# The attention and route pipelines of a transformer kernel, with all turns written out instead of a loop over eight of them

## The chip, the cores and the metric

The kernel runs on one core of a Trainium2 chip. A core has five engines that run their own streams of instructions and meet through semaphores: TensorE (PE, with its weight loads as PEld), VectorE (DVE), ScalarE (ACT), GpSimd (POOL) and SyncE (SP, which here only issues transfers). The metric is the time of one execution on the device in microseconds (us); lower is better.

## What is computed

The input `x` has 16 sequences of 256 tokens with 128 features, in f32. Two layers are applied, each as half a feed-forward part, an attention part, and the other half of the feed-forward part, with the same weights for both halves:

```
x = x + 0.5 * L0_ffn(layernorm(x))     # attention with biases, 16 heads, then 1 expert of 8 (argmax), relu
x = x + L0_attn(layernorm(x))          # causal attention with position slopes
x = x + 0.5 * L0_ffn(layernorm(x))
x = x + 0.5 * L1_ffn(layernorm(x))     # 2 experts of 8 (softmax gates), silu, plus a shared expert
x = x + L1_attn(layernorm(x))          # attention in a band of 64 keys around the query
x = x + 0.5 * L1_ffn(layernorm(x))
```

The first kind of feed-forward part holds a full attention of its own ahead of its experts. All heads have 8 features.

## The kernel before, in words

The kernel is a chain of ten stages ("phases"), with a barrier of all engines between them: loading; full attention with routing to one expert; experts; causal attention; full attention; experts; a route phase (layer norm and routing to two experts); experts; band attention with routing; experts; and a last phase that adds the experts' rows. `attention_phase` builds all four attention phases (kinds full, causal, full, band), `route_phase` the route phase and `moe_phase` the expert phases.

An attention phase treats one sequence (256 rows, two tiles of 128) per turn, as a software pipeline. In turn `i` the engines work on several sequences at once: the layer norm of sequence `i`, queries, keys and values of `i-1`, the first scores and their maxima of `i-3`, the second scores and exponentials of `i-4` and `i-5`, the output of `i-5`, the routing of `i-6` and the scatter of rows of `i-7`. A turn of the tensor and vector engines has 16 steps `s`. Buffers are kept for four sequences (`DEEP`), so the buffer of a turn is `i % 4`. Each engine has a function `body(i, r)` for one turn; the order of work in it is written by hand, and `run_pipeline` (line 233) strings the turns together. An attention phase has 23 turns (0 to 22), the route phase 19.

`run_pipeline` as it is called here (`lead` is 8) writes turns 0 to 7 out, runs turns 8 to 15 as a loop on each engine with two passes of four turns, and writes the turns from 16 on out. In the written turns `i` is a number: wait values, addresses and the stages that a turn has are all constants. In the loop `i` is a register of the engine: the values that waits compare with and the addresses are worked out by register instructions. There is one more difference. In the loop, and only there, `stand_apart` puts an instruction of its own behind a wait, one that increments a semaphore nobody waits for:

```python
def stand_apart(eng, count, b):
    if not isinstance(b, int):
        eng.sem_inc(count.passed, 1)
```

It is called by GpSimd after nearly all of its waits (lines 345 to 682, 814, 819) and by VectorE at lines 373, 384, 389, 498 and 999.

The steps that the rows below touch are: line 842 (ScalarE takes the turned row maxima, once a turn from turn 4 on), line 949 (VectorE writes the maxima as bf16, at the start of its turn; in the band kind line 945 precedes it), line 1013 (VectorE's maxima of the first scores), line 1024 (the tensor engine's scores), line 500 (VectorE's last statistics for the routing, at the end of its turn), lines 511 and 515 (GpSimd turns them into a reciprocal root), lines 348 and 353 (GpSimd copies the row numbers of a sequence and gathers its expert rows), lines 379 and 382 (VectorE adds the gathered rows), line 965 (VectorE adds the bias to the values). In the route phase lines 411 and 412 are the layer norm's reciprocal root, once a turn from turn 1 on, and lines 680 and 685 copy the slots of a sequence and scatter its rows.

The expert phases have a loop of their own (line 1331), which the change does not touch.

Of the kernel before, what the change touches and what calls it, by code (L numbers as in the profile page):

```python
# [31 lines left out]
SEQS, SEQ, D = 16, 256, 128  # L32
# [24 lines left out]
DEEP = 4  # L57
# [174 lines left out]

def run_pipeline(eng, body, last, lead=4):

    for i in range(lead):
        body(i, i % DEEP)
    with eng.Fori(0, (SEQS - lead) // DEEP) as turn:
        for j in range(DEEP):
            body(turn * DEEP + (lead + j), (lead + j) % DEEP)
    for i in range(SEQS, last + 1):  # L240
        body(i, i % DEEP)


# [457 lines left out]
def attention_phase(nc, c, t, n, kind, terms, layer):  # L701
# [5 lines left out]
    with ExitStack() as ctx:  # L707
# [48 lines left out]
        def _(sp):  # L756
# [9 lines left out]
            def body(i, r):  # L766
# [30 lines left out]
                if rt and rt.layer:  # L797
                    rt.scatter_shared(nc, sp, i - 6, (r - 6) % DEEP)

            run_pipeline(sp, body, SEQS + 6, LEAD)  # L800
            for b in range(SEQS - DEEP, SEQS):
                sp.wait_ge(*operands_in.at(b, b % DEEP, 0))
# [4 lines left out]
        @block.gpsimd  # L807
        def _(pool):
            def body(i, r):
                f.gather(nc, pool, i, r)  # L810
                if live(i - 1):

                    pool.wait_ge(qk_taken.sem, qk_taken.after(i - 1))
                    stand_apart(pool, qk_taken, i - 1)
                    split.begin()
                    split.step(nc.gpsimd.tensor_tensor(rest[:, 0, :, :], qk[:, :, :], part[:, 0, :, :], ALU.subtract))
                    split.step(nc.gpsimd.tensor_tensor(part[:, 1, :, :], qk[:, :, :], part[:, 0, :, :], ALU.subtract))
                    pool.wait_ge(split.sem, split.so_far(i - 1))
                    stand_apart(pool, split, i - 1)
                    split.step(nc.gpsimd.tensor_tensor(part[:, 2, :, :], rest[:, 0, :, :], part[:, 1, :, :],  # L820
                                                       ALU.subtract))
                    split.end()
                f.rsqrt(nc, pool, i)
                if rt:
                    rt.scatter(nc, pool, i - 7, (r - 7) % DEEP)
                f.add_bo(nc, pool, i)
                if rt:
                    rt.rsqrt(nc, pool, i - 5)

            run_pipeline(pool, body, SEQS + 6, LEAD)  # L830
            if rt:
                pool.wait_ge(rt.scattered.sem, rt.scattered.after(SEQS - 1))

        @block.scalar
        def _(act):
            def body(i, r):
                for u in range(8):
# [51 lines left out]
                    if u == 7 and live(i):  # L889
# [6 lines left out]
                        ins.then_inc(nT_taken.sem, 1)  # L896

            run_pipeline(act, body, SEQS + 6, LEAD)

        @block.vector  # L900
# [843 lines left out]
```

## Time and profile before

| what | us |
|---|---|
| three runs: lowest, median, highest | 2930.55, 2938.67, 2939.19 |
| profiled execution: its own time | 2932.42 |
| its span, from the first to the last instruction | 2930.7 |
| tensor engine busy | 2127.8 (73% of the span) |
| VectorE, ScalarE, GpSimd busy | 1617.2, 944.5, 841.0 |
| mean granted tensor clock, as a share of full speed | 0.878 |

The phases can be told apart in the profile by their lines: line 1331 (the loop of the expert phases) runs from 466 to 538 us, from 1367 to 1438, from 1684 to 1986 and from 2522 to 2825; the branch of `run_pipeline`, line 237, runs at 236 to 322 us (first full phase), 757 to 849 (causal), 1137 to 1223 (second full), 1550 to 1610 (route) and 2263 to 2379 (band). Busy shares over the whole span mix phases with different limits, so rows of single turns say more than the table.

### The profile page before, as it was taken

What the parts mean: (1) busy time and instruction counts of PE and PEld (TensorE: products, weight loads), DVE (VectorE), ACT (ScalarE), POOL (GpSimd) and SP (SyncE); (2) the same over time, 40 slices, a digit from 0 to 9 for tenths busy, and PEclk for the clock granted to TensorE, in tenths of its full rate; (3) what the DMA queues carried; (4) which work ended last, traced back from release to release, by engine and by line L of the source; (5) the groups of instructions that cost most, each with busy time, mean ns of one, the idle gap of its engine ahead of it and who ended that gap; (6) DMA issues with size and microseconds to landing.
All of it is one profiled execution on the core that took longest, in us unless ns stands there. A gap on an engine that the chain in (4) does not pass through costs nothing. (4 is left out here: it accounts for less than half of the span.)

```text
span 2930.7 us, 58993 instructions
## 1 busy us (share of the span) xinstructions
PE 2127.8 (73%) x17926; PEld 1491.5 (51%) x17949; DVE 1617.2 (55%) x4901; ACT 944.5 (32%) x1692; POOL 841.0 (29%) x1157
## 2 busy tenths in 40 slices
PE   2788859569886688877721599994676785999970
PEld 1455536457674355544511366663565674666640
DVE  4688743256663688853354444443677775444443
ACT  1566533124443355642200122221333342222210
POOL 5344310233311344410066100003455543000016
PEclk9999979779998799988955799996888897999995
DMA  5121101222211221201132111112222220111113
GB/s 161 62 71 63 52 21 44 53 72 72 66 62 22 70 68 63 68 11 44 50 93 91 39 40 39 39 38 61 84 74 78 70 69 31 45 38 38 38 49 94
DMA packets 191865, 171.80 MB, mean 59 GB/s; under 512 B 24048, under 2 KB 168840, under 8 KB 191312
## 3 DMA queue, kind: packets, MB, share of 16 engines
q1 hardware_dynamic: 174256, 139.86, 15.5%
q0 software_dynamic: 13056, 27.29, 3.1%
q8 instruction: 111, 1.82, 0.3%
q10 hardware_dynamic: 4352, 2.10, 0.2%
q14 instruction: 90, 0.74, 0.1%
HBM read 103.32 MB, written 65.27 MB: 58 GB/s over the span
## 5 line engine op out<-in xcount | busy, mean ns | idle before, releaser
L1013 DVE TENSOR_REDUCE m<-ps 128x2 f32<-128x512 f32 (+2 forms) x1024 | 601.1, 604 | 263.5 <-PE ps L1027 174.7
L850 ACT ACTIVATE prob<-ps 128x1024 f32<-128x1024 f32 (+2 forms) x512 | 455.0, 889 | 558.3 <-PE ps L1027 349.1
L1519 PE MATMUL ps<-w,xT 128*128 x980 | 487.4, 614 | 53.1 <-issue 46.7
L1402 DVE COPY hidT<-ps 128x512 f32<-128x512 f32 x284 | 196.5, 692 | 459.9 <-PE ps L1534 459.7
L1024 PE MATMUL ps<-k,q 96*128 96x256 bf16 (+2 forms) x2048 | 390.0, 270 | 58.2 <-DVE m L1013 43.4
L1024 PE MATMUL ps<-q,k 110*128 110x256 bf16 (+2 forms) x2048 | 340.6, 264 | 49.0 <-DMA q<-mT 42.1
L1027 PE MATMUL ps<-mask,idb 128*128 128x128 bf16 (+1 forms) x2048 | 344.9, 236 | 0.0
L1544 PE MATMUL ps<-w,hidT 128*128 x2272 | 300.8, 276 | 2.6 <-DVE y L1409 2.3
L1425 ACT ACTIVATE sg<-ps 128x512 f32<-128x512 f32 x206 | 123.0, 597 | 541.9 <-PE ps L1519 541.9
L1544 PEld LDWEIGHTS ps<-w,hidT 128*128 128x128 f32 x2272 | 276.1, 192 | 3.8 <-issue 3.8
L1024 PEld LDWEIGHTS ps<-k,q 96*128 96x128 bf16 (+1 forms) x2048 | 199.7, 102 | 116.7 <-DVE m L1013 81.4
L1082 PE MATMUL ps<-prob,v 128*32 128x256 f32 (+4 forms) x4608 | 249.3, 341 | 6.7 <-ACT oT L858 4.8
L1519 PEld LDWEIGHTS ps<-w,xT 128*128 128x128 f32 x980 | 166.8, 194 | 171.9 <-issue 171.2
L1024 PEld LDWEIGHTS ps<-q,k 110*128 110x128 bf16 x2048 | 201.2, 102 | 100.7 <-DMA q<-mT 40.2
L685 POOL DMA_INDIRECT rows<-rows,s_idx x192 | 192.9, 1005 | 76.5 <-POOL s_idx L680 37.5
L1027 PEld LDWEIGHTS ps<-mask,idb 128*128 128x128 bf16 x2048 | 210.3, 103 | 6.9 <-issue 1.4
L348 POOL COPY y_idx<-posn 128x4 int32<-128x4 int32 (+1 forms) x48 | 8.8, 183 | 651.8 <-POOLq L292 640.4
L1534 PE MATMUL ps<-idf,hid 128*128 128x128 f32 x1136 | 171.6, 274 | 2.1 <-DVE hid L1413 2.0
L1581 POOL DMA_INDIRECT A<-outs,posn x64 | 60.6, 947 | 387.2 <-PEq L1561 368.0
L1534 PEld LDWEIGHTS ps<-idf,hid 128*128 128x128 f32 x1136 | 133.8, 142 | 68.5 <-issue 60.1
L1082 PEld LDWEIGHTS ps<-prob,v 128*32 128x32 f32 x4608 | 118.2, 112 | 87.3 <-issue 32.6
L1168 PE MATMUL ps<-idf,oT 128*128 128x128 f32 x512 | 89.8, 302 | 85.9 <-DVE v L965 48.9
(177 smaller groups left out, 2851.0 us busy)
## 6 DMA issues: line engine op xcount, KB each, us to landing
parts<-part SPq DMA_DIRECT2D x128, 192.0 KB, 2.3
x_in<-rows SPq DMA_DIRECT2D x284, 64.0 KB, 1.8
outs<-y SPq DMA_DIRECT2D x284, 64.0 KB, 1.5
q<-parts SPq DMA_DIRECT2D x128, 96.0 KB
k<-parts SPq DMA_DIRECT2D x128, 96.0 KB
q<-parts SPq DMA_DIRECT2D x128, 64.0 KB
k<-parts SPq DMA_DIRECT2D x128, 64.0 KB
w<-in_w SPq DMA_DIRECT2D x16, 432.0 KB, 3.8
```

Of the source, the lines that this page charges most:

```text
L685: nc.gpsimd.indirect_dma_start(out=c.rows[:, :], out_offset=bass.IndirectOffsetOnAxis(ap=self.idx[:, t, k:k + 1], axis=0), in_=self.rows[: ...
L850: nc.scalar.activation(prob[:, unit % 4, :, 0:kind.width], second_ps[unit % 2][:, :, 0:kind.width], ACT.Exp, scale=SCALE).then_inc(exp_don ...
L1013: ins = nc.vector.reduce_max(m[:, qt, :, u], first_ps[s % 2][:, 0:2 * count].rearrange("p (h k) -> p h k", h=2), AX)
L1024: nc_ins = nc.tensor.matmul(out, lhsT, rhs, start=True, stop=mask is None)
L1027: nc_ins = nc.tensor.matmul(out[:, at[0]:at[1]], c.idb[:, :], cols_, start=False, stop=True)
L1082: ins = nc.tensor.matmul(pv_ps[32 * g:32 * g + 32, to:to + count], c.v[:, rb, kt, 4 * j + g, :], prob[:, (2 * j + g // 2) % 4, g % 2, at:a ...
L1168: ins = nc.tensor.transpose(misc[:, j * P:(j + 1) * P], oT[:, j, qt * P:(qt + 1) * P], c.idf[:, :])
L1402: nc.vector.tensor_copy(hidT[:, k % 2, :], hT_ps[k % 2]).then_inc(h_taken.sem, 1)
L1425: ins = nc.scalar.activation(sg[:, (k + 1) % 2, :], up_ps[(k + 1) % 2][0], ACT.Silu)
L1519: ins = nc.tensor.matmul(up_ps[(k + 1) % 2][w], xT[:, (k + 1) % 2, :], c.w[:, bass.ds(e * stride + w * FF, FF)], start=True, stop=bool(layer))
L1534: ins = nc.tensor.transpose(hT_ps[k % 2][:, f * P:(f + 1) * P], hid[:, k % 2, f * P:(f + 1) * P], c.idf[:, :])
L1544: ins = nc.tensor.matmul(y_ps[:, 0:D], hidT[:, (k - 1) % 2, f * P:(f + 1) * P], c.w[:, bass.ds(e * stride + (ups * FF + f * D), D)], start ...
```

## The change

`run_pipeline` writes out all turns from 0 to the last, for every engine, in all four attention phases and in the route phase. `i` is then a number in every turn, so that nothing is computed in registers there and `stand_apart` adds nothing. The order of the work in a turn, the buffers, the waits between engines and the transfers are as before. The parameter `lead` has no effect any more.

```diff
 def run_pipeline(eng, body, last, lead=4):
 
-    for i in range(lead):
-        body(i, i % DEEP)
-    with eng.Fori(0, (SEQS - lead) // DEEP) as turn:
-        for j in range(DEEP):
-            body(turn * DEEP + (lead + j), (lead + j) % DEEP)
-    for i in range(SEQS, last + 1):
+    for i in range(last + 1):
         body(i, i % DEEP)
```

## Rows read from the trace of the kernel before

**Rows 1.** Busy time by stretch: full, causal, route turn; us, then engines, clock, DMA

```profile
265.00:284.60 19.60, 17.10 (x165) 11.07 (x165) 16.72 (x53) 12.15 (x18) 9.84 (x16) 1.00 0.19 64
712.00:731.30 19.30, 17.11 (x218) 13.50 (x218) 12.74 (x32) 9.64 (x16) 6.59 (x8) 1.00 0.21 68
1578.30:1589.40 11.10, 2.01 (x11) 1.43 (x11) 5.87 (x39) 0.60 (x2) 7.33 (x10) 0.50 0.27 87
```

**Rows 2.** Line 237: branches; count, shortest/median/longest in ns, first and last start

```profile
L237 PEldq COMPARE_BRANCH  x10: 76/146/4178, 237.5 to 2377.2; - x10
L237 DVEq COMPARE_BRANCH  x10: 50/60/78, 238.6 to 2378.3; - x10
```

**Rows 3.** Line 90, the increments of stand_apart on GpSimd, same columns

```profile
L90 POOLq EVENT_SEMAPHORE  x496: 17/17/17, 163.2 to 2379.0; - x166
```

**Rows 4.** Timeline behind the branch, first full phase; start, length, [idle before it]

```profile
241.65 0.18 DVE L949 CAST mb<-m 128x32 bf16<-128x32 f32 x1 [2.58 <-issue]
```

**Rows 5.** Timeline behind the tensor engine's branch, causal and band phase

```profile
770.42 0.39 PE L1024 MATMUL ps<-q,k 110*128 110x256 bf16 x1 [2.64 <-issue]
...
2270.95 0.32 PE L1024 MATMUL ps<-q,k 110*128 110x160 bf16 x1 [3.84 <-issue]
```

**Rows 6.** Line 842 in stretches: full (three), second full, causal (two), band

```profile
L842 ACT ACTIVATE mT<-ps x2: 356/356/356, 143.3 to 163.1; 16x256 bf16<-16x256 bf16 x2
...
L842 ACT ACTIVATE mT<-ps x9: 356/356/372, 163.1 to 324.3; 16x256 bf16<-16x256 bf16 x9
...
L842 ACT ACTIVATE mT<-ps x4: 356/356/356, 265.6 to 324.3; 16x256 bf16<-16x256 bf16 x4
...
L842 ACT ACTIVATE mT<-ps x9: 356/356/373, 1063.6 to 1225.2; 16x256 bf16<-16x256 bf16 x9
...
L842 ACT ACTIVATE mT<-ps x3: 356/356/356, 656.1 to 693.8; 16x256 bf16<-16x256 bf16 x3
...
L842 ACT ACTIVATE mT<-ps x9: 356/356/357, 693.8 to 852.2; 16x256 bf16<-16x256 bf16 x9
...
L842 ACT ACTIVATE mT<-ps x9: 356/356/373, 2164.2 to 2381.0; 16x256 bf16<-16x256 bf16 x9
```

**Rows 7.** Line 411 in the route phase: written turns, then loop turns

```profile
L411 POOL TENSOR_SCALAR rs<-mv x5: 249/249/285, 1485.1 to 1522.5; 128x2 f32<-128x2 f32 x5
...
L411 POOL TENSOR_SCALAR rs<-mv x9: 242/253/285, 1522.5 to 1611.6; 128x2 f32<-128x2 f32 x9
```

**Rows 8.** Timeline of GpSimd, route phase: a written turn, then a loop turn

```profile
1508.28 1.01 POOL L685 DMA_INDIRECT rows<-rows,s_idx  x1 [0.28 <-POOL s_idx L680]
...
1580.08 0.18 POOL L348 COPY y_idx<-posn 128x4 int32 x1 [0.60 <-POOL rs L412]
...
1584.53 1.01 POOL L685 DMA_INDIRECT rows<-rows,s_idx  x1 [0.86 <-POOL s_idx L680]
```

**Rows 9.** Timeline of VectorE, band phase: turns 7 and 8, then turn 14

```profile
2135.49 0.24 DVE L500 BATCH_NORM_AGGREGATE r_mv<-r_stats 128x2 f32<-128x6 f32 x2
...
2146.55 1.25 DVE L379 SCALAR_TENSOR_TENSOR X<-A,gates,X 128x128 f32<-128x128 f32 x4
...
2161.28 0.23 DVE L500 BATCH_NORM_AGGREGATE r_mv<-r_stats 128x2 f32<-128x6 f32 x2
...
2187.16 0.24 DVE L500 BATCH_NORM_AGGREGATE r_mv<-r_stats 128x2 f32<-128x6 f32 x2
...
2325.21 0.24 DVE L500 BATCH_NORM_AGGREGATE r_mv<-r_stats 128x2 f32<-128x6 f32 x2
...
2337.11 0.60 DVE L379 SCALAR_TENSOR_TENSOR X<-A,gates,X 128x128 f32 x2
...
2352.34 0.24 DVE L500 BATCH_NORM_AGGREGATE r_mv<-r_stats 128x2 f32<-128x6 f32 x2
```

**Rows 10.** DMA queue of 16 KB code blocks, 100 to 164 us, then 164 to 320: packets, MB

```profile
q8 instruction: 4, 0.07, 0.4%
...
q8 instruction: 6, 0.10, 0.3%
```

## The prediction

> **What bounds the kernel now.** I read the busy time of each engine stage by stage first, because the change touches five of the ten stages (the four attention phases and the route phase) and no other. In a turn of an attention phase that lies in the loop, the tensor engine is busy 17.1 of 19.6 us in the full kind and 17.1 of 19.3 us in the causal kind, with VectorE close behind in the full kind [rows 1]. There one turn is set by tensor work and the maxima of VectorE that free its banks. In the route phase no engine is busy all the time; GpSimd has most, 7.3 of 11.1 us [rows 1], and its own order shows why it sets the pace: its instructions follow one another with no wait for another engine, only with small idle times of its own [rows 8].
>
> Second, I looked for what the loop itself costs: the rows of line 237 (its branch), and the idle time of each engine just behind the branch. Third, I compared the length of a turn that is already written out with that of a turn in the loop, in the same phase. The kernel before holds both, so it carries its own experiment: turns 0 to 7 and 16 to 22 stand written out, turns 8 to 15 run as two passes of a loop over four turns. Each phase takes one backward branch per engine, in front of turn 12.
>
> **What the change removes.** (a) The backward branch. In the first full phase VectorE goes on 2.58 us after its last instruction, with no wait that the trace shows [rows 4]. In the causal phase the tensor engine itself stands still for 2.64 us, in the band phase for 3.84 us [rows 5]; its branch took up to 4178 ns, that of VectorE up to 78 ns [rows 2]. I read it as the supply of instructions: the engine has nothing to wait for but its next code.
>
> The Trainium skill ("Runtime: NRT & Kernel Launch", Instruction fetch mechanics) says that a taken branch out of the window of loaded code waits for a transfer of code, while code in sequence is brought in ahead; the idle times behind the branch agree with it. By that rule alone only the stall goes, and the rest of the sum below would be left out.
>
> (b) The single semaphore increments of `stand_apart` (line 90), which exist only where the turn number is a register: 496 on GpSimd alone [rows 3]. In the written-out code a wait belongs to the instruction behind it; in the loop a wait, the increment and the register work stand between two instructions. (c) The register work for wait values and addresses on all five engines.
>
> **What it adds.** Four more turns of code per engine and phase: in an attention phase 23 written turns in place of 15 written and 4 looped ones, all executed once. No transfer, no buffer, no wait between engines changes, and the order on every queue (that of SP and GpSimd too) stays. A static address takes the place of a computed one.
>
> **The sum, phase by phase.** I take the length of the eight loop turns from one marker and replace it by eight turns at the written rate.
>
> Full, first time. Line 842 runs once a turn. From turn 8 to turn 16 it moves from 163.1 to 324.3, so 161.2 us for eight turns; the last three turns take 58.7, so 19.6 each; the written turn 7 took 19.8 [rows 6]. The branch is therefore 161.2 - 8 x 19.6 = 4.4 us (the 2.6 of idle time, then the refilling of a pipeline in which PE, VectorE and ScalarE were in step). Eight written turns cost 8 x 19.6 = 156.8 if they equal the late loop turns, and 8 x 19.8 = 158.4 if they equal turn 7; the gain lies between 2.8 and 4.4. I take 3.6. Here the register work hides beside tensor work, so it gives nothing back. The second full phase has 1225.2 - 1063.6 = 161.6 us [rows 6], and by the same two rates 3.2 to 4.8; I take 4.0.
>
> Causal. Eight loop turns take 852.2 - 693.8 = 158.4 us; two written turns take 693.8 - 656.1 = 37.7, so 18.85 each [rows 6]. 158.4 - 8 x 18.85 = 7.6 us. The tensor engine is the bound here, and its sequencer does register work before every score group, so that (c) counts beside the branch.
>
> Band. Eight loop turns take 2381.0 - 2164.2 = 216.8 us, 27.1 each [rows 6]. A turn is one circle: VectorE finishes the statistics for the router (line 500), GpSimd takes the reciprocal root and issues the gather, VectorE adds the landed rows (line 379), then the values (line 965), and so to the next line 500. Written turn 7: 2135.49 to 2146.55 to 2161.28, that is 11.06 + 14.73 = 25.8. A late loop turn: 2325.21 to 2337.11 to 2352.34, that is 11.90 + 15.23 = 27.1 [rows 9]. Both parts hold register work, the first one the increments on GpSimd too. 216.8 - 8 x 25.8 = 10.4 us. Little of that is the branch, since the turns right after it run shorter and make part of it good.
>
> Route. Line 411 runs once a turn on GpSimd. Four written turns take 1522.5 - 1485.1 = 37.4, so 9.35 each; the eight loop turns take 1611.6 - 1522.5 = 89.1, so 11.1 each [rows 7]. GpSimd shows where 1.75 us go: behind each small copy the first gather or scatter waits 0.86 us in the loop and 0.28 us in a written turn, and line 348 waits 0.60 us where it followed at once before [rows 8]. 89.1 - 8 x 9.35 = 14.3 us. What is late next in a turn of 9.35 us: nothing that I see, as GpSimd is without a pause also in the written turns, and VectorE has 5.9 us of work in 11.1 [rows 1].
>
> Together 3.6 + 4.0 + 7.6 + 10.4 + 14.3 = 39.9 us. The profiled execution took 2932.42 us (span 2930.7); less 39.9 that is 2892.5. This execution lies 6.25 us under the median of the runs shown, whose three times fall into a lower one (2930.55) and two higher (2938.67, 2939.19). I cannot tell which the next runs will resemble, so I add half the distance: 2895.
>
> **Bounds.** Low end of the gain: the full phases at turn 7's rate (2.8 + 3.2), causal 7.2 (0.1 us in the 37.7 moves it by 0.4), band nothing (the written turns drift up to 27.1 as the loop's did after turn 8), route 10 (a third of its gain lost to landings): 23 us. High end: full 4.4 + 4.8, causal 8.0, band 11.2 and route 15.1 (0.1 us a turn more), and 3 for turns that fall below today's written ones where all engines lose register work at once: 47 us. From the median less 23 to the lowest run less 47: 2916 to 2884.
>
> **Rivals.**
> 1. The written turn 7 is no steady state. It is the first with all stages, and may live on slack; the loop turn right after it took 25.9 as well (2161.28 to 2187.16) before the phase settled at 27.1 [rows 9]. Then the band phase gives nothing, and the sum is 29.5: 2905. Against it: the 1.3 us between the two circles lie in stretches with register work [rows 9]. Chance 0.15.
> 2. Only the branches go. The register work and the increments were hidden and something else holds the turns at their loop length: 4.4 + 4.8 in the full phases, the 2.6 of idle time in the causal one, nothing in band and route: 12 us, so 2923. For it: in the full phases it is so. Against it: causal and route turns that are written out are shorter today. Chance 0.06.
> 3. Slower: the supply of code. Written turns bring in every instruction once, where the tensor engine's loop in the full phases could be run again from what was loaded (its branch there took a fraction of a us, the low times of its row [rows 2]). In 64 us of written turns the queue of 16 KB code blocks moved 4 packets, in 156 us of loop turns 6 [rows 10]; the written rate would be 10 there. One transfer per 16 us over some 680 us of attention turns is 42 blocks; were each to stop its engine as the branch does, at 2.6 us, it would cost up to 110 us and the time would be near 3000. It decides from 40 / 2.6 = 15 exposed blocks. Against it: over the written turns of the same stretch no engine has an idle time without a releaser that is near 2.6 us. Chance 0.03 that it outweighs the gain.
>
> The Trainium skill (same page and section) puts the tensor engine's code window at 2048 instructions and the others' at 512, and calls crossing a block in sequence mostly hidden; an estimate by it is that rival 3 costs nothing. The short branch of the tensor engine in the full phases and its long one in the others agree with some such limit; no row here shows the sizes.
>
> 4. More than the sum: the written turns 8 to 15 settle below turn 7, by the high end above: 47 us, 2888 or less. Chance 0.08.
>
> **How the numbers follow.** The forecast, 2895, has 0.68; the rivals 0.15, 0.06, 0.03 and 0.08. The range 2884 to 2912 holds the forecast, rival 1 and most of rival 4. What this kernel's times can tell from no change is about 0.3%, 9 us. All cases but rival 3 and a small part of rival 2 are faster by more: 0.95 faster, 0.03 same, 0.02 slower.
>
> **What would show it.** In the profile after, line 237 has no branch and line 90 no row. The idle times of 2.6 to 3.8 us in front of turn 12 are gone. Line 411 of the route phase keeps 9.35 us through turns 8 to 15, line 842 keeps 19.6 to 19.8, 18.85 and 19.6 to 19.8 in the first three attention phases, and line 500 25.8 in the band phase. The expert phases and the last phase keep their lengths to about 1 us. The prediction is wrong if the written turns 8 to 15 are longer than turn 7, if new idle times without a releaser appear where code blocks are loaded, or if an expert phase grows by what its predecessor gains.

## The result, and the profile after

The changed kernel takes 2888.0 us (median of four runs, 2885.8 to 2892.8) against 2938.7 before: a ratio of 0.9836, interval 0.9814 to 0.9858. The forecast was 2895, and the range held the time. The profiled execution took 2885.9 us (span 2884.0), 46.6 less than that of before; the sum had said 39.9.

The same marker lines, five lines higher in the file, give the eight turns that were a loop. First ScalarE's line 837 in the full, causal, second full and band phase, then GpSimd's line 406 in the route phase (count, shortest/median/longest in ns, first and last start):

```profile
L837 ACT ACTIVATE mT<-ps x9: 357/357/357, 163.3 to 321.4; 16x256 bf16<-16x256 bf16 x9
...
L837 ACT ACTIVATE mT<-ps x9: 357/357/357, 691.0 to 841.6; 16x256 bf16<-16x256 bf16 x9
...
L837 ACT ACTIVATE mT<-ps x9: 357/357/357, 1054.9 to 1212.7; 16x256 bf16<-16x256 bf16 x9
...
L837 ACT ACTIVATE mT<-ps x9: 357/357/357, 2131.7 to 2334.5; 16x256 bf16<-16x256 bf16 x9
...
L406 POOL TENSOR_SCALAR rs<-mv x9: 242/247/253, 1507.6 to 1582.4; 128x2 f32<-128x2 f32 x9
```

Against [rows 6, 7]:

| eight turns, us | before | after | gain | forecast |
|---|---|---|---|---|
| full | 161.2 | 158.1 | 3.1 | 3.6 |
| causal | 158.4 | 150.6 | 7.8 | 7.6 |
| second full | 161.6 | 157.8 | 3.8 | 4.0 |
| band | 216.8 | 202.8 | 14.0 | 10.4 |
| route | 89.1 | 74.8 | 14.3 | 14.3 |
| sum | | | 43.0 | 39.9 |

The span itself fell by 46.7 us; the other 3.7 lie outside these turns and are taken up in the section on the prediction. No row of `stand_apart` and no branch of `run_pipeline` is left in the trace. VectorE's work in front of turn 12 of the first full phase, where it had stood for 2.58 us [rows 4], now follows without a pause (start and length in us; line 944 is the line 949 of before):

```profile
239.58 0.24 DVE L495 BATCH_NORM_AGGREGATE r_mv<-r_stats 128x2 f32<-128x6 f32 x2
239.74 0.15 DVE L944 CAST mb<-m 128x32 bf16<-128x32 f32 x1
239.80 0.17 DVE L639 TENSOR_TENSOR placed<-place,best 128x16 f32<-128x16 f32 x1
```

In the route phase GpSimd's gather and scatter wait 0.29 and 0.28 us behind the small copies, as in a written turn of before; in the loop it was 0.86 [rows 8]:

```profile
1555.91 1.09 POOL L348 DMA_INDIRECT A<-outs,y_idx  x1 [0.29 <-POOL y_idx L343]
...
1558.74 1.01 POOL L680 DMA_INDIRECT rows<-rows,s_idx  x1 [0.28 <-POOL s_idx L675]
```

The circle of the band phase, which was 11.9 + 15.2 us in the loop [rows 9], is 11.0 + 13.8 in this turn, one of the shorter ones:

```profile
2281.20 0.24 DVE L495 BATCH_NORM_AGGREGATE r_mv<-r_stats 128x2 f32<-128x6 f32 x2
...
2292.21 1.25 DVE L374 SCALAR_TENSOR_TENSOR X<-A,gates,X 128x128 f32<-128x128 f32 x4
...
2306.04 0.24 DVE L495 BATCH_NORM_AGGREGATE r_mv<-r_stats 128x2 f32<-128x6 f32 x2
```

And the code queues (packets, MB, share) moved 115 and 78 packets; before it was 111 and 90:

```profile
q8 instruction: 115, 1.88, 0.3%
...
q14 instruction: 78, 0.64, 0.1%
```

### The profile page after: what moved, and what is told of

The parts are those of the page before. It is cut to its first block and busy times, and to the rows that moved or that the text cites. A ratio compares the mean times of both kernels' runs of the same rounds, so it can differ in the third digit from the quotient of the medians.

```text
span 2884.0 us, 54785 instructions
## 1 busy us (share of the span) xinstructions
PE 2111.9 (73%) x17948; PEld 1484.0 (51%) x17949; DVE 1604.3 (56%) x4901; ACT 942.2 (33%) x1692; POOL 841.7 (29%) x1157
## 5 line engine op out<-in xcount | busy, mean ns | idle before, releaser
L1514 PE MATMUL ps<-w,xT 128*128 x980 | 485.0, 611 | 53.1 <-issue 46.6
L1022 PEld LDWEIGHTS ps<-mask,idb 128*128 128x128 bf16 x2048 | 209.8, 102 | 6.7 <-issue 1.1
L343 POOL COPY y_idx<-posn 128x4 int32<-128x4 int32 x48 | 8.8, 184 | 641.3 <-POOLq L287 639.0
L811 POOL TENSOR_TENSOR rest<-qk,part 128x512 f32<-128x512 f32 x64 | 74.5, 1165 | 270.9 <-ACT part L872 270.9
```

The source lines that it names most:

```text
L1022: nc_ins = nc.tensor.matmul(out[:, at[0]:at[1]], c.idb[:, :], cols_, start=False, stop=True)
L1514: ins = nc.tensor.matmul(up_ps[(k + 1) % 2][w], xT[:, (k + 1) % 2, :], c.w[:, bass.ds(e * stride + w * FF, FF)], start=True, stop=bool(layer))
```

## The experiments

The question was which part of the loop each phase had paid for: its branch, the increments of `stand_apart`, or the register work; and on which engine. Ratios are against the kernel before, run beside each on the same chip. Lengths of turns come from the one profiled execution of each kernel.

**Increments put back, all engines.** Everything is written out, but turns 8 to 15 have the increments of the loop (edit against the changed kernel):

```diff
 def stand_apart(eng, count, b):
-    if not isinstance(b, int):
+    if APART[0]:
         eng.sem_inc(count.passed, 1)
...
     for i in range(last + 1):
+        APART[0] = lead <= i < SEQS
         body(i, i % DEEP)
```

> All turns written out as in the changed kernel, but turns 8 to 15 keep the single semaphore increments behind the waits (GpSimd and VectorE), with constants: no branch, no register work. Theory A (the increments and the split waits are what slows GpSimd in the loop): the route stretch of eight turns grows from 74.8 us back to 82 to 89, the band stretch from 202.8 to about 209, the full (158.1, 157.9) and causal (150.6) stretches stay; span 2895 to 2905, against 2884.0 of the changed kernel. Rival B (the register work is the price, the increments are free): route 75 to 77, band 203 to 204, span 2884 to 2888.

Measured: 2921.0 us, 0.9937 [0.992, 0.9954], span 2910.9. Increments, then line 837 (now 840) in the full, causal and band phase and line 406 (now 409) in the route phase:

```profile
L91 POOLq EVENT_SEMAPHORE  x496: 17/17/43, 164.9 to 2359.6; - x166
...
L840 ACT ACTIVATE mT<-ps x9: 356/356/356, 164.8 to 322.5; 16x256 bf16<-16x256 bf16 x9
...
L840 ACT ACTIVATE mT<-ps x9: 356/356/356, 689.5 to 842.8; 16x256 bf16<-16x256 bf16 x9
...
L840 ACT ACTIVATE mT<-ps x9: 356/356/356, 2147.7 to 2361.4; 16x256 bf16<-16x256 bf16 x9
...
L409 POOL TENSOR_SCALAR rs<-mv x9: 242/250/294, 1511.2 to 1598.1; 128x2 f32<-128x2 f32 x9
```

That is 157.7, 153.3, 213.7 and 86.9. The increments alone take away again 12.1 of the 14.3 in the route phase, 10.9 of the 14.0 in the band phase and 2.7 in the causal one, and nothing in the full ones. An increment takes 17 ns; the price is paid by what stands behind it. GpSimd's transfers wait as in the loop again:

```profile
1568.10 1.08 POOL L351 DMA_INDIRECT A<-outs,y_idx  x1 [0.86 <-POOL y_idx L346]
...
1571.51 1.01 POOL L683 DMA_INDIRECT rows<-rows,s_idx  x1 [0.86 <-POOL s_idx L678]
```

So 0.58 us at each such place, with no register in sight. In the trace one instruction carries both the wait and the increment, so the run does not tell which of the two makes the next one late. The theory that the increments carry the route phase held; more of the band phase was theirs than it had said (213.7 where about 209 was expected), the causal phase was to stay, and the span came out longer than the 2895 to 2905 expected.

**Increments on GpSimd alone.** The edit against the run just shown:

```diff
-    if APART[0]:
+    if APART[0] and eng.engine == mybir.EngineType.Pool:
```

> As the run with all turns written out and the increments in turns 8 to 15, but the increments on GpSimd alone, none on VectorE. That run gave route 86.9, band 213.7, causal 153.4. Theory A (GpSimd's own increments and split waits make the price, in band through the gather that VectorE waits for): route 86.9 again, band 210 to 213, causal 150.6 to 151.5, full within 0.5 of 158; span about 2906. Rival F (in band VectorE's increments behind its sums hold up values and routing as much): band 206 or less, route 86.9, span about 2900.

Measured: 2910.2 us, 0.991 [0.9892, 0.9928]. Causal, band, route:

```profile
L840 ACT ACTIVATE mT<-ps x9: 356/356/356, 691.5 to 843.1; 16x256 bf16<-16x256 bf16 x9
...
L840 ACT ACTIVATE mT<-ps x9: 356/356/356, 2149.9 to 2359.7; 16x256 bf16<-16x256 bf16 x9
...
L409 POOL TENSOR_SCALAR rs<-mv x9: 243/279/285, 1511.7 to 1598.9; 128x2 f32<-128x2 f32 x9
```

151.6, 209.8, 87.2: GpSimd's increments are all of the route phase's price, 7.0 of 10.9 in the band phase and 1.0 of 2.7 in the causal one; VectorE's 112 are the rest. Theory A held, with the band and causal phase within 0.2 us of its ranges.

**One engine written out, the others in the loop.** Three kernels, each with the call of one engine changed; here GpSimd's:

```diff
-def run_pipeline(eng, body, last, lead=4):
+def run_pipeline(eng, body, last, lead=4, written=False):
+    if written:
+        lead = last + 1
     for i in range(lead):
         body(i, i % DEEP)
+    if written:
+        return
...
-            run_pipeline(pool, body, SEQS + 6, LEAD)
+            run_pipeline(pool, body, SEQS + 6, LEAD, True)
```

GpSimd:

> Only GpSimd's turns are written out; the four other engines keep the loop with its branch. Theory A (route is GpSimd's order alone, and in band GpSimd has the part from line 500 to line 379 of the circle): route 89.1 to 75, band 216.8 to about 211, full and causal unchanged (161.2, 158.4, 161.6); span about 2930.7 - 14 - 6 = 2911. Rival D (the loop's price is spread over all engines, so that one alone gains little): route 85 or more, band 216, span above 2925.

VectorE:

> Only VectorE's turns are written out. Theory A (in the full phases the stall at the branch is VectorE's own, since the tensor engine's branch is short there): both full stretches fall by 3 to 4.5 us, to 157 to 158; causal stays at 158.4 (there the branch of the tensor engine stalls); band falls by 3 to 6, to about 212; route stays 89.1; span about 2917. Rival E (the stall is common to all engines' branches, so taking away one leaves it): full 160 to 161.6, span above 2925.

The tensor engine:

> Only the tensor engine's turns are written out; the others keep loop, branch, increments. Theory A (in the causal phase the branch that stalls and the register work that counts are the tensor engine's): causal 158.4 to about 152, full unchanged at 161 (VectorE's branch stalls there), band 216.8 to 215, route 89.1; span about 2922. Rival G (in causal the price lies with increments on GpSimd and VectorE, as the run with increments alone gave 153.4 of 158.4): causal 154 to 156, that is the branch gone and 0.3 us a turn left; span about 2926.

Measured: GpSimd 2920.8 us, 0.9936 [0.992, 0.9953]; VectorE 2913.2, 0.9908 [0.9892, 0.9925]; tensor engine 2928.2, 0.9974 [0.9964, 0.9984]. GpSimd written (line 837 is 846 here; first full phase, its late turns, the band phase, then the route phase):

```profile
L846 ACT ACTIVATE mT<-ps x9: 357/357/373, 163.8 to 329.8; 16x256 bf16<-16x256 bf16 x9
...
L846 ACT ACTIVATE mT<-ps x4: 357/357/358, 269.8 to 329.8; 16x256 bf16<-16x256 bf16 x4
...
L846 ACT ACTIVATE mT<-ps x9: 357/357/358, 2155.7 to 2365.5; 16x256 bf16<-16x256 bf16 x9
...
L415 POOL TENSOR_SCALAR rs<-mv x9: 243/248/256, 1528.4 to 1603.3; 128x2 f32<-128x2 f32 x9
```

The whole gain of the route phase is there (74.9), and 7.0 us of the band phase; but the full phase, which was to stay at 161.2, got longer, 166.0, with late turns of 20.0 us against 19.6 [rows 6]. VectorE written, full and band phase:

```profile
L846 ACT ACTIVATE mT<-ps x9: 357/357/358, 163.9 to 320.2; 16x256 bf16<-16x256 bf16 x9
...
L846 ACT ACTIVATE mT<-ps x9: 357/357/358, 2149.2 to 2357.8; 16x256 bf16<-16x256 bf16 x9
```

156.3, less than in the changed kernel, and without the pause in front of turn 12: the branch that cost in the full phase was VectorE's. The band phase falls by 8.2 us to 208.6, more than the 3 to 6 expected. The tensor engine written, full and causal phase:

```profile
L846 ACT ACTIVATE mT<-ps x9: 356/356/373, 165.2 to 326.4; 16x256 bf16<-16x256 bf16 x9
...
L846 ACT ACTIVATE mT<-ps x9: 356/356/356, 692.8 to 846.8; 16x256 bf16<-16x256 bf16 x9
```

The full phase keeps its 161.2. The causal phase loses 4.4 us, once, at the place of the branch; its turns stay at 19.25 although the tensor engine has no register work left. The rival, which put the turns' price on GpSimd's and VectorE's increments and the causal phase at 154 to 156, fits; theory A's 152 does not. In the band phase the tensor engine alone is worth 1.3 us (215.5). With 7.0 of GpSimd and 8.2 of VectorE that is 16.5, more than the 14.0 of all together, so the engines' shares overlap there and cannot be added up.

**A loop of one pass over all eight turns**, meant to keep the register work without a backward branch:

```diff
-    for i in range(last + 1):
+    for i in range(lead):
+        body(i, i % DEEP)
+    with eng.Fori(0, 1) as turn:
+        for j in range(SEQS - lead):
+            body(turn * (SEQS - lead) + (lead + j), (lead + j) % DEEP)
+    for i in range(SEQS, last + 1):
         body(i, i % DEEP)
```

> The loop of the kernel before with one pass over eight turns in place of two passes over four: register work and increments stay, the backward branch is never taken. Theory A (the branch is worth about 4.4 us in each of the first three attention phases and little in band and route): full 161.2 to 156.8, causal 158.4 to 154, second full 161.6 to 157, band 216.8 to about 214.5, route 89.1 unchanged; span 2930.7 to about 2915. Rival C (the branch is the whole price of the loop): the span falls to that of the changed kernel, 2884 to 2890.

Measured: 2893.4 us, 0.984 [0.9823, 0.9856]. A loop of one pass has a constant for its number, so the registers and the increments vanished with it. What remained is a branch that is not taken, and the changed kernel's full phase (158.1):

```profile
L842 ACT ACTIVATE mT<-ps x9: 356/356/356, 162.8 to 320.9; 16x256 bf16<-16x256 bf16 x9
...
L237 DVEq COMPARE_BRANCH  x5: 49/55/55, 317.8 to 2339.2; - x5
```

It missed its question, but shows that a loop block which is passed through costs nothing that can be measured. Register work by itself, without branch and increments, wasn't tried in another way.

**GpSimd's addition one turn later.** Why do written full turns take 19.73 us where the loop's late ones took 19.6? Line 433 of VectorE (438 before) runs as a pair. In the changed kernel its two instructions take 341 and 750 ns. In the kernel before, both took about 340 in the loop, but in the turns written out ahead of it one of each pair was long already (first line written turns, second line loop turns, of before):

```profile
L438 DVE TENSOR_SCALAR n<-X,mv,rs x6: 340/548/782, 114.1 to 153.8; 128x128 f32<-128x128 f32 x6
...
L438 DVE TENSOR_SCALAR n<-X,mv,rs x16: 339/341/343, 173.3 to 315.3; 128x128 f32 x16
```

GpSimd, then VectorE, first of the changed kernel:

```profile
292.13 0.76 POOL L443 TENSOR_TENSOR A<-A,bc 128x256 f32<-128x256 f32 x1 [0.90 <-DVE A L427]
...
291.96 1.01 DVE L433 TENSOR_SCALAR n<-X,mv,rs 128x128 f32<-128x128 f32 x2
...
L433 DVE TENSOR_SCALAR n<-X,mv,rs x4: 341/546/750, 292.0 to 312.2; 128x128 f32<-128x128 f32 x4
```

then of the loop of the kernel before (lines 448 and 438):

```profile
296.63 0.73 POOL L448 TENSOR_TENSOR A<-A,bc 128x256 f32 x1
...
295.43 0.60 DVE L438 TENSOR_SCALAR n<-X,mv,rs 128x128 f32 x2
```

The written GpSimd is ready early, waits 0.90 us for VectorE's line 427 and starts within line 433's pair; in the loop it came 0.6 us behind it. The same line with GpSimd alone written out, then with VectorE alone:

```profile
L442 DVE TENSOR_SCALAR n<-X,mv,rs x4: 341/546/756, 300.1 to 320.4; 128x128 f32 x4
...
L442 DVE TENSOR_SCALAR n<-X,mv,rs x4: 339/342/344, 291.5 to 311.3; 128x128 f32<-128x128 f32 x4
```

The run with longer full turns has the collision, the one with the shorter ones does not. If the collision is the price, moving the addition away gives it back:

```diff
+                f.add_bo(nc, pool, i - 1)
                 f.rsqrt(nc, pool, i)
                 if rt:
                     rt.scatter(nc, pool, i - 7, (r - 7) % DEEP)
-                f.add_bo(nc, pool, i)
```

> The changed kernel, with GpSimd's addition to A (line 448) moved by one turn to behind the splitting of the next sequence, so that it no longer runs while VectorE normalises (line 438). Theory A (in the written-out full phases the two collide in every turn: the two instructions of line 438 take 1092 ns together in the trace after against 681 before): line 438 back to about 681, full turns 19.73 to 19.3, both full stretches 158.1 to 154.8; other phases as in the changed kernel; span about 2884 - 9 = 2875. Rival H (the turn is bound by the tensor engine and VectorE's 0.4 us is hidden): full stretches stay at 158, span 2884 to 2890.

Measured: 2878.8 us, 0.9808 [0.979, 0.9826].

```profile
L433 DVE TENSOR_SCALAR n<-X,mv,rs x4: 339/342/344, 289.4 to 309.6; 128x128 f32<-128x128 f32 x4
...
L837 ACT ACTIVATE mT<-ps x9: 357/357/357, 163.2 to 318.4; 16x256 bf16<-16x256 bf16 x9
```

Both of the pair are short again and the eight turns take 155.2 us, 2.9 less (theory A had 154.8; the rival, that they stay at 158, falls). The second full phase takes 155.0. The ratio's interval overlaps a little with that of the changed kernel, so it is the turns that show the gain. Each written-out turn of these phases has the same order, so all of them gain. The Trainium skill ("SBUF — State Buffer", Who interferes with whom) says that some VectorE instructions and GpSimd share one pair of ports, that whoever comes first keeps it for the whole instruction, and names `tensor_scalar` among those that can need it. The trace agrees: the one of the pair that meets GpSimd's addition takes 750 instead of 341 ns.

**The changed kernel once more**, to see what returns of the 3.7 us outside the eight turns.

> The changed kernel itself once more, for a second profile of the same program. Theory A (the eight middle turns of each phase are the same to 0.3 us in every run, and what varies are the tails, with the granted clock): stretches 158.1, 150.6, 157.9, 202.8 and 74.7 us again, and turns 16 to 19 of the attention phases at either 54.8 or 56 to 58 us in the full kind and 50.7 or 53 to 54 us in the causal kind; span 2880 to 2891. Rival K (the middle turns vary as well): stretches off by over 1 us.

Measured: 2891.2 us, 0.9839 [0.9821, 0.9857]; the eight turns 158.0, 150.8, 157.9, 202.9 and 75.1, all within 0.3 us of the first time. Theory A held. The largest differences outside the eight turns are in two tails (turns 16 to 19, written out before and after). In the second full phase the tail went from 57.9 to 54.8 us, in the causal phase from 50.7 to 54.0: together next to nothing, so they do not explain the 3.7. The first execution of the changed kernel by windows (us, busy time of PE, PEld, VectorE, ScalarE, GpSimd, granted clock, DMA share, GB/s): tails of both full phases and the causal one, then a stretch of the first and the same stretch of the second full phase:

```profile
321.40:379.30 57.90, 49.18 (x469) 29.62 (x467) 42.69 (x121) 30.63 (x41) 12.54 (x18) 0.94 0.09 29
1212.70:1267.50 54.80, 46.18 (x469) 28.63 (x467) 42.62 (x121) 30.37 (x40) 12.50 (x18) 1.00 0.10 32
841.60:895.60 54.00, 48.67 (x628) 37.96 (x625) 29.41 (x66) 23.65 (x37) 3.43 (x3) 0.94 0.08 25
...
338.40:340.10 1.70, 1.03 (x9) 0.46 (x8) 1.48 (x5) 1.70 (x4) 0.75 (x2) 1.00 0.13 53
340.10:341.80 1.70, 1.27 (x10) 0.53 (x14) 1.70 (x5) 0.12 (x1) 0.82 (x2) 0.59 0.10 38
341.80:343.50 1.70, 1.70 (x15) 0.70 (x8) 0.07 (x1) 0.00 (x0) 1.40 (x2) 0.50 0.11 39
...
1229.70:1231.40 1.70, 1.04 (x9) 0.48 (x8) 1.48 (x5) 1.70 (x4) 0.76 (x2) 1.00 0.18 67
1231.40:1233.10 1.70, 1.26 (x18) 0.53 (x18) 1.70 (x5) 0.14 (x1) 0.81 (x2) 1.00 0.14 53
1233.10:1234.80 1.70, 1.70 (x19) 1.49 (x16) 0.52 (x2) 1.16 (x2) 1.40 (x2) 1.00 0.14 48
```

and the first full tail of the second execution:

```profile
322.10:376.90 54.80, 46.17 (x469) 28.62 (x467) 42.59 (x120) 30.37 (x40) 12.53 (x18) 1.00 0.10 31
```

The same code takes 57.9 us where the clock falls to 0.50 (1.2 GHz) in between and 54.8 where it stays at 2.4 GHz. In the 1.7 us just before, the tensor engine was busy 1.03 us in the one and 1.04 in the other. The twelve profiled executions (before, the changed kernel twice, nine variants) sort in the same way:

| tail of a phase, us | no fall of the clock | one | two |
|---|---|---|---|
| full (24 tails) | 54.8 to 55.2 | 56.3 to 57.2 | 57.9 to 58.0 |
| causal (12 tails) | 50.7 | 52.3 to 54.4 | none seen |

So the two tails moved by 3 us, one in each direction, with the clock. Full tails with and without falls stand in one and the same execution. The causal tail had its fall in both executions of the changed kernel and none in that of before, but none either in the next kernel, whose attention code is that of the changed one. Why the clock fell in one place and not in the other stays open.

**The expert phases' loop written out too**, on top of the changed kernel. This loop has four blocks per pass and makes 60 passes in the four phases together.

```diff
-            with eng.Fori(0, turns) as turn:
-                for k in range(lead, lead + 4):
-                    body(turn, k)
-            for k in range(lead + 4 * turns, blocks + 1):
+            for k in range(lead, blocks + 1):
                 body(0, k)
...
-                if k in (lead, lead + 4 * turns):
-                    look_up(turn, k - 1, 6)
+                if k >= lead and (k - lead) % 4 == 0:
+                    look_up(turn, k - 1, min(6, blocks - k + 1))
```

> The changed kernel with the loops of the four expert phases written out too (expert numbers still read from the table, four to six at a time, as in the loop). Theory A (what a loop costs is its taken branch and its register work): the tensor engine idles 0.73 to 1.0 us at line 1519 once per pass of four blocks, 60 passes; a part of it is the reading of the table, which stays. The branch is 0.21 us of it, 60 x 0.2 = 12 us, and up to 45 us if the register work of the wait values is the rest: span 2840 to 2872. Rival I (the idle time is the reading of the table alone): span 2878 to 2886.

Measured: 2855.4 us, 0.9729 [0.9713, 0.9745]. One expert phase by its tensor line, and the tensor engine's idle time at that line without a releaser in all four phases (total us, times, longest); the changed kernel:

```profile
L1514 PE MATMUL ps<-w,xT x412: 592/592/1214, 1616.6 to 1965.0; 128*128 x138
...
PE ps L1514 <- issue: 46.6, 64, 0.9
```

with the loop written out:

```profile
L1511 PE MATMUL ps<-w,xT x412: 592/592/1214, 1606.2 to 1942.0; 128*128 x138
...
PE ps L1511 <- issue: 14.8, 64, 0.4
```

348.4 us became 335.8. The idle time fell by 46.6 - 14.8 = 31.8 us, 0.5 at each place, and the span by 31.2 (2884.0 to 2852.8). The rival, that this idle time is the reading of the table alone, falls; what remains of it is 0.2 us a place. Branch and register work of this loop were not taken apart.

**Both together.**

> The changed kernel with both further edits: expert loops written out, and the addition of line 448 moved by a turn. Theory A (the two act in different phases and add up): expert phases as in the run with written-out experts (127, 125.5, 348.4, 350.3 us), full stretches 155 us; span 2852.8 - 6 to 9 = 2844 to 2847. Rival J (a fall of the tensor clock in the tails of the attention phases takes part of it back): 2848 to 2856.

Measured: 2850.3 us, 0.9699 [0.9682, 0.9716], the shortest of all. The profiled execution, the fastest of five, has a span of 2841.6, under the 2844 to 2847 expected; those of the other four are 2846.6 to 2850.0. So the two edits add up to within a few us.

## Why the prediction was right, and where not

**Route** (forecast 14.3, measured 14.3): right in size and place; GpSimd's waits fell to those of a written turn, and GpSimd written alone gives all of it. By difference 12 us are GpSimd's increments and 2 the rest of its loop.

**Band** (10.4, 14.0): the term that was sized too low. The rate of turn 7, 25.8 us, was taken for all eight. After the change the turns take between 24.6 and 25.8 us, 202.8 / 8 = 25.35 on average, and turn 7 was one of the longer; (25.8 - 25.35) x 8 = 3.6 us. Rival 1 had doubted turn 7 in the other direction, and fell. "Both parts hold register work" named a minor cause: with the increments back 10.9 us of the gain are gone, and all else, branches included, is 216.8 - 213.7 = 3.1. That little of it is the branch was right.

**Causal** (7.6, 7.8): right in size, wrong in the cause. The step "its sequencer does register work before every score group, so that (c) counts" failed: with the tensor engine alone written out the turns stayed at 19.25 us. The price is its branch, once, 4.4 us, and the increments on GpSimd and VectorE, 2.7; that leaves 0.7 for the rest, register work of all engines included (what it adds on top of the other two; alone it was not tried). The size did not rest on the cause, as it was read from turns that already stood written out.

**Full** (3.6 and 4.0; 3.1 and 3.8): the branch was VectorE's, as [rows 4] showed. The step "the register work hides beside tensor work, so it gives nothing back" failed: two effects stood against each other. The loop had kept two instructions apart that in written-out turns collide every time, at 0.4 us a turn. Without the collision the eight turns take 155.2 us, 19.4 each, less than the loop's late ones at 19.6; so the loop did cost something beside its branch, and the collision hid it. With VectorE alone written out there is no collision and the turns take 156.3 us; written out everywhere, 158.1. The sum came near because one of its two rates was that of turn 7, 19.8, a written turn with the collision in it.

**Outside the turns**: the sum had no term for 3.7 us. Two tails went with the clock, one 3.1 us shorter, the other 3.3 longer, which leaves nothing of it. Of the expert phases one lost 1.8 us, the others moved by at most 0.6; but that one, whose code is the same in all kernels but the last two, takes 348.4 to 350.7 us among their executions. The rest are parts of up to 1.8 us in either direction. Turns 4 to 8 of the causal phase, written out before and after, take 82.6 us before, and 84.1 and 82.6 in the two executions of the changed kernel. So the 3.7 us are no more than such parts move by themselves.

**From sum to time**: 39.9 became 46.7 in the span through 3.1 more in the eight turns and 3.7 outside them. Half the distance to the median was 3.1 us, of which the forecast added 2.5; that widened the gap, though the four runs lie within 7 us, with the profiled one near their lower end. The bounds worked out were 2884 to 2916, the range given ends at 2912 without a reason; neither decided anything.

**Rivals**: 4 (more than the sum, 47 us, 2888) is what the time came out at, 46.6 us and 2888.0; of its mechanism, turns that settle below turn 7, the band phase shows 3.6 us. 2 (only the branches) falls, as turns in route, band and causal phase became shorter. 3 (code supply) falls: 193 packets of code where there were 201, and no stall in the place of the old ones. That code in sequence comes in ahead, as the Trainium skill says ("Runtime: NRT & Kernel Launch", Instruction fetch mechanics), agrees with it.

## What to carry to other kernels

A kernel that holds the same turn written out and in a loop carries its own measurement of the loop; take the written rate from more than one turn, since one may be longer than the average, and compare single instructions in both kinds: the collision stood in the written turns before the change. A wait that must stand apart from its instruction can cost much more than its own 17 ns, and here it did so only where its engine was on the path that sets the pace: look there for the idle time in front of the next instruction. When delays go from an engine off the path, look at what it will now run at the same time as.

## What the runs showed of the hardware that was not expected

- A loop's branch costs by engine and place: VectorE 2.6 us idle in the full phase, the tensor engine 2.6 to 3.8 us in the causal and band phase [rows 4, 5] (4.4 us of the causal phase's time). Not taken, VectorE's took 49 to 55 ns and the full phase paid nothing for it.
- 496 increments on GpSimd cost some 20 us in route, band and causal phase (12.4, 7.0 and 1.0) and at most 0.4 in each full one, near the 0.3 by which a repeat differed. There GpSimd is busy 9.8 of 19.6 us [rows 1].
- One VectorE `tensor_scalar` of 128x128 f32 went from 341 to 750 ns beside a GpSimd `tensor_tensor`, and cost the full phase about 0.4 us a turn.
